# Score operands reloaded by SyncE in line with the ring tiles, and the value stage's means and the order behind it rearranged

## The chip, the cores and the metric

The kernel runs on all 8 cores of one Trainium2 chip, one program, each core on its own 1,024 of the 8,192 tokens. The metric is the device time in microseconds of the slowest core, the median over runs.

## The reference

One adaLN layer: attention across the heads of each token, then a feed-forward block with ternary weights.

```python
mod = (silu(c) @ wmod).reshape(1, 6, 1, -1)       # sa, ca, ga, sb, cb, gb; ga, gb kept >= 0.25 in size
h = layernorm(x) * (1 + ca) + sa
q, k = split(h @ Wq.T) * SCALE, split(h @ Wk.T)   # 32 half heads of 64
v = (h @ Wv.T)                                    # 16 heads of 128
att = softmax(einsum('bnqd,bnkd->bnqk', q, k))    # 32x32 for each token
diff = att[:, :, :16, :16] - lam * att[:, :, 16:, 16:]
out = rms_norm(einsum('bnah,bhnd->bnad', diff, v)) * (1 - LAM_INIT)
x = x + ga * (out.reshape(b, n, 2048) @ Wo.T + bo)
h = layernorm(x) * (1 + cb) + sb
# weight_quant(w): round(w / mean(abs(w))) clipped to -1..1, times mean(abs(w))
gate, up = bitlinear(h, w_gate), bitlinear(h, w_up)
x = x + gb * bitlinear(fwht(silu(gate) * up), w_down)
```

## The kernel before

Each core runs its stages in order: layer statistics and modulation vectors, 32 steps of query and key projection, 64 value blocks with the per-token scores of four groups of heads woven in, the attention values, the output projection in 32 steps, then the feed-forward. A matrix product is three bf16 products (high and low parts). All float32 weights come through one ring of four 1 MB tiles: "W" tiles are projection weights, "G" tiles are rows of wmod, "M" tiles are feed-forward weights that ScalarE reads only for mean(abs(w)), 192 in all, "F" tiles are the same weights read again to be quantised. SyncE issues the ring's loads in the order of `ring_order`, each when the tile four places ahead has been used. The projected queries and keys are spilled to DRAM (qscr, kscr); `qk_load` brings a group's 4 MB back into Q2 and K2, and `scores(i, ...)` uses them after blocks 5 to 12, 19 to 26, 33 to 40 and 47 to 54. Q2 and K2 have one buffer each, so a reload can begin only when the scores of the group before are done. ScalarE is a single stream of evictions, spills, high parts, means and exponentials, in the order in which they stand in the program.

Of the kernel before, what the change touches and what calls it, by code (L numbers as in the profile page):

```python
# [44 lines left out]
def build_program():  # L45
# [321 lines left out]
    for s in range(32):  # L367
        ring_order.append(("W", s + 2))
        for j in range(2):
            ring_order.append(("G", 32 + 2 * s + j))  # L370
            ring_order.append(("M", nm))
            nm += 1
    VB_MEANS = [(2, 3)[b % 2] if b < 28 else 1 for b in range(32)]
    for b in range(32):
        if b % 4 in (0, 1) and b < 28:
            ring_order.append(("W", 34 + 2 * (b // 4) + b % 4))
        for j in range(VB_MEANS[b]):
            ring_order.append(("M", nm))
            nm += 1
    ring_order += [("W", 48), ("W", 49)]  # L380
    WO_MEANS = [(1 if u < 10 else 2) for u in range(32)]
    WO_CONV = {30: (0, 1), 31: (2, 3)}
    for u in range(32):
# [56 lines left out]
        return arena(128 + 8 * (pos[("F", t)] % NRING), 1024).bitcast(I16)  # L440


    S0 = (5, 19, 33, 47)
    SMB = {}
    for i in range(4):
        SMB[(S0[i] + 5) // 2] = (i, 0)
# [116 lines left out]
    def sp_prog(q):  # L563
        q.dma_start(out=CST[:], in_=cst[:]).then_inc(cst_ld, 16)
        for part in range(4):
            q.dma_start(
                out=X[:, part * 4096:(part + 1) * 4096].rearrange("p (c t) -> p c t", t=1024),
                in_=xT[part * 512:(part + 1) * 512, :].rearrange("(c p) t -> p c t", p=128)
            ).then_inc(x_ld[part], 16)

        q.wait_ge(x_ld[0], 16)
        q.dma_start(out=XR, in_=xT[0:128, 512:1024]).then_inc(x_ld[0], 16)

        def ring_free(n):
            if n < NRING:
                return
            pk, pi = ring_order[n - NRING]
            if pk == "W":
                q.wait_ge(whi_done, pi + 1)
                q.wait_ge(wlo_done, pi + 1)  # L580
            elif pk == "M":
                q.wait_ge(mean_done, pi + 1)
            elif pk == "F":
                q.wait_ge(clip_done, pi + 1)
            elif pi < 16:
                q.wait_ge(gemv_done, pi + 1)
            elif pi < 32:
                q.wait_ge(gemvp_done, pi - 15)
            else:
                q.wait_ge(gemv_done, pi - 15)  # L590

        def ring_load(n):
            kind, i = ring_order[n]
            ring_free(n)
            q.dma_start(out=ring(n), in_=ring_src(kind, i)).then_inc(ring_ld[n % NRING], 16)

        def tg_load(j):
            q.dma_start(out=tgu8(j), in_=tG[j * 128:(j + 1) * 128, :]).then_inc(tg_ld[j % 8], 16)

        for rn in range(fbase + 4):  # L600
            ring_load(rn)
        for n in range(NU):
            if n < NAB:
                for t in FPLAN[n]:
                    ring_load(fbase + t)
            if n == NAB - 2:
                for i in range(4):
                    q.wait_ge(tst_done[i], 32 * 4)
                q.wait_ge(u_done, NAB - 2)
                for j in range(4):  # L610
                    tg_load(j)
            if n == NAB:
                q.wait_ge(clip_done, 192)
                for i in range(8):
                    q.wait_ge(spill_done[i], 32 * 2)
                q.dma_start(out=U0[:, 0:8192], in_=uscr[0:128, 0:8192]).then_inc(uq_ld[0], 16)
                q.wait_ge(u_done, NAB)
                for j in range(4, 8):
                    tg_load(j)
            if NAB < n < NU and 2 * (n - NAB) + 7 < 32:  # L620
                q.wait_ge(u_done, n)
                tg_load(2 * (n - NAB) + 6)
                tg_load(2 * (n - NAB) + 7)
            if n == NAB + 2:
                for i in range(8):
                    q.wait_ge(spill_done[i], 32 * 3)
                q.wait_ge(fsp_done[0], 32)
                for c2 in range(2):
                    q.dma_start(
                        out=U0[:, 8192:16384].rearrange(  # L630
                            "p (g x) -> p g x", g=2)[:, :, c2 * 2048:(c2 + 1) * 2048],
                        in_=uscr[0:128, 8192:16384].rearrange(
                            "p (g x) -> p g x", g=2)[:, :, c2 * 2048:(c2 + 1) * 2048]
                    ).then_inc(uq_ld[1 + c2], 16)

        def wd_load(i):
            if i >= 64:
                return
            if i >= 3:
                q.wait_ge(dn_done, i - 2)  # L640
            q.dma_start(out=WDT[i % 3],
                        in_=tD[(i % 16) * 128:(i % 16 + 1) * 128, :]).then_inc(wd_ld[i % 3], 16)

        for i in range(4):
            q.wait_ge(dst_done[i], 16 * (NB // 4))
        q.wait_ge(fsp_done[0], 32)
        q.wait_ge(fsp_done[1], 96)
        wd_load(0)
        q.wait_ge(u_done, NU)
        for i in range(1, 64):  # L650
            wd_load(i)
# [100 lines left out]
    def act_prog(s_):  # L752
# [34 lines left out]
        def mean(m):  # L787
            ring_wait(s_, "M", m)
            sl = ring_slot("M", m)
            s_.activation(sl, sl, AF.Abs, accum_out=redp[:, m:m + 1]).then_inc(mean_done, 1)  # L790
# [37 lines left out]
                    s_.wait_ge(qks_done[d], 32 * (11 if d < 2 else 10))  # L828
            s_.activation(vev(b), vbank(b), AF.Copy).then_inc(vev_done, 1)

        def qk_load(i):
            for j, (dst, src) in enumerate(((Q2, qscr), (K2, kscr))):
                for par in range(2):
                    wp = 2 * i + par
                    s_.dma_start(
                        out=dst[64 * par:64 * par + 64, :],
                        in_=src[wp * 256:(wp + 1) * 256, :].rearrange("(d a) x -> d (a x)", a=4)
                    ).then_inc(qk_ld[2 * j + par], 16)

        def vg_load(u):  # L840
            s_.dma_start(
                out=vgr(u).rearrange("p (g e) -> p g e", e=128),
# [26 lines left out]
        for s in range(32):  # L869
            w_hi(s + 2)  # L870
            for j in range(2):
                if s >= 1:
                    qk_evict(s - 1, j)
                mean(m)
                m += 1
            if s >= 1:
                qk_spill(s - 1)
# [25 lines left out]
        for b in range(32):  # L903
            if b == 0:
                qk_evict(31, 0)
                qk_evict(31, 1)
                qk_spill(31)
            else:
                v_evict(b - 1)
            if b >= 28:  # L910
                v_spill(b - 1)
            if b == 1:
                s_.wait_ge(mvsum_done, 6)
                qk_load(0)
            if b % 4 in (0, 1) and b < 28:
                w_hi(34 + 2 * (b // 4) + b % 4)
            if b in SMB:
                if SMB[b][1] == 1 and SMB[b][0] < 3:
                    s_.wait_ge(score_done, 2 * SMB[b][0] + 2)
                    qk_load(SMB[b][0] + 1)  # L920
                sm_exp(*SMB[b])
            if b >= 29:
                for j in range(4 * (b - 29), 4 * (b - 28)):
                    av_slot(j)
            for j in range(VB_MEANS[b]):
                mean(m)
                m += 1
            if b == 28:
                s_.wait_ge(score_done, 8)
                s_.wait_ge(vs_done[0], 16 * 10)  # L930
                s_.wait_ge(vs_done[1], 16 * 9)
                s_.wait_ge(vs_done[2], 16 * 9)
                for u in range(3):
                    vg_load(u)
            if 1 <= b < 28:
                v_spill(b - 1)
        v_evict(31)
        v_spill(31)
        w_hi(48)
        for d in range(3):  # L940
            s_.wait_ge(vs_done[d], 16 * (11 if d < 2 else 10))
        vg_load(8)
        w_hi(49)
        s_.wait_ge(dt_done, 16)
        for part in range(2):
# [2 lines left out]
                in_=xT[part * 1024:(part + 1) * 1024, 0:512].rearrange("(f p) t -> p f t", p=128)  # L948
            ).then_inc(xp_ld, 16)

        for j in range(NAVIN, AVX):
            av_slot(j)


        def wo_bias(u):
# [480 lines left out]
    def dve_prog(v):  # L1436
# [77 lines left out]
        def w_lo(w):  # L1514
            v.wait_ge(whi_done, w + 1)
            v.tensor_tensor(wlo(w), ring_slot("W", w), whi(w),  # L1516
                            op=ALU.subtract).then_inc(wlo_done, 1)
# [106 lines left out]
        for b in range(32):  # L1624
            if b % 4 in (0, 1) and b < 28:
                w_lo(34 + 2 * (b // 4) + b % 4)
            if b == 1:
                mv_final(5)
            if b in SMB:
                sm_front(*SMB[b])  # L1630
            if b - 1 in SMB:
                sm_back(*SMB[b - 1])
            if b == 28:
                bd(0)
                bd(1)
            if b >= 29:
                for j in range(4 * (b - 29), 4 * (b - 28)):
                    av_slot(j)
        w_lo(48)
        w_lo(49)  # L1640
        for j in range(NAVIN, AVX):
            av_slot(j)

        def x2_make(u):
# [509 lines left out]
```

## Time and profile before

| | value |
|---|---|
| median time | 3287.8 us |
| lowest, highest of 3 runs | 3286.93, 3421.05 us |
| the profiled execution's own time | 3300.79 us |
| its span, slowest core (all cores 3262.6 to 3299.2) | 3299.2 us |

```profile
## 1 busy us (share of the span) xinstructions
PE 3071.5 (93%) x18884; PEld 1778.7 (54%) x19068; DVE 1805.1 (55%) x1812; ACT 1322.9 (40%) x1238; POOL 152.9 (5%) x224
## 2 busy tenths in 40 slices
PE   6899999999899898699998899999999998989999
...
PEclk9889999999999899899999999999999999999999
DMA  9879597979999995658998888779979873775854
...
## 4 chain that ended last, share of the span: by engine, by line
PE 64%; DMA 17%; DVE 7%; DVEq 4%; ACT 4%; issue 3%; ACTq 1%; SPq 0%; POOL 0%; POOLq 0%
```

The first part gives each engine's busy time over the whole span. The second cuts the span into 40 slices of about 82 us, each digit a tenth: the value stage is slices 11 to 16. The last gives the shares of the chain of work that ended last.

### The profile page before, as it was taken

The page shows a single profiled execution, that of the slowest core. Times are in us where ns is not written, and L with a number is a line of the kernel's source. Part 1 is how long each engine was busy: PE and PEld are TensorE (multiplying, and loading weights), DVE is VectorE, ACT ScalarE, POOL GpSimd, SP SyncE. Part 2 cuts the span into 40 slices and gives each one's busy share as a digit, 9 for nine tenths or more (in the row PEclk, how much of TensorE's full clock was granted, in tenths as well). Part 3 has the DMA queues.
Part 4 walks back from the last instruction along what each step waited for, and adds up shares of the span by engine and source line. Part 5 has one row for each costly group of instructions (what it writes and reads, how often), then busy time and mean ns, then how long its engine had stood idle before and what let it go on. Part 6 is the DMA issues. An engine that isn't in the chain of part 4 may idle for free.

```text
span 3299.2 us, 48253 instructions; the slowest of 8 cores (3262.6 to 3299.2 us)
## 1 busy us (share of the span) xinstructions
PE 3071.5 (93%) x18884; PEld 1778.7 (54%) x19068; DVE 1805.1 (55%) x1812; ACT 1322.9 (40%) x1238; POOL 152.9 (5%) x224
## 2 busy tenths in 40 slices
PE   6899999999899898699998899999999998989999
PEld 3234444444688777454443444444444443878888
DVE  4753232323132225654666876576666687988851
ACT  2343232323356553356776555554554502011100
POOL 0000000000000000000001110001001010000000
PEclk9889999999999899899999999999999999999999
DMA  9879597979999995658998888779979873775854
GB/s 315 264 250 304 184 309 230 305 235 304 266 279 307 290 285 177 194 204 291 312 317 279 302 258 285 261 233 302 297 250 297 257 271 102 262 240 197 275 179 145
DMA packets 192576, 850.70 MB, mean 258 GB/s; under 512 B 16480, under 2 KB 73824, under 8 KB 110816
## 3 DMA queue, kind: packets, MB, share of 16 engines
q1 hardware_dynamic: 97552, 680.06, 65.0%
q10 hardware_dynamic: 70800, 83.63, 9.0%
q0 software_dynamic: 24000, 83.90, 6.7%
q8 instruction: 155, 2.54, 0.3%
q14 instruction: 69, 0.57, 0.1%
HBM read 746.87 MB, written 100.66 MB: 257 GB/s over the span
## 4 chain that ended last, share of the span: by engine, by line
PE 64%; DMA 17%; DVE 7%; DVEq 4%; ACT 4%; issue 3%; ACTq 1%; SPq 0%; POOL 0%; POOLq 0%
PE PS L1158 20%; PE PS L1355 20%; PE PS L1417 7%; PE PS L1315 5%; PE PS L1198 4%; DMA AR<-wuP 4%; DMA AR<-wP 3%; PE PS L1365 3%; DMA AR<-kscr 2%; DMA AR<-wgP 2%; DMA AR<-wmP 2%; PE PS L1124 2%; DMA AR<-wdP 1%; DVEq L2016 1%; ACT AR L992 1%
## 5 line engine op out<-in xcount | busy, mean ns | idle before, releaser
L1355 PE MATMUL PS<-AR 128*128 128x512 bf16 x4010 | 903.2, 382 | 10.9 <-ACT AR L959 4.6
L1355 PEld LDWEIGHTS PS<-AR 128*128 128x128 bf16 (+1 forms) x4096 | 403.0, 98 | 539.0 <-issue 91.4
L1158 PE MATMUL PS<-AR 128*128 128x512 bf16 x3008 | 672.1, 383 | 16.1 <-ACT AR L864 9.1
L790 ACT ACTIVATE AR<-AR 128x2048 f32<-128x2048 f32 x192 | 379.4, 1979 | 388.2 <-DMA AR<-wgP 236.3
L1158 PEld LDWEIGHTS PS<-AR 128*128 128x128 bf16 x3072 | 302.5, 99 | 384.3 <-issue 28.7
L1417 PE MATMUL PS<-AR 128*128 128x256 bf16 x4096 | 462.9, 277 | 29.0 <-DVE AR L1942 16.9
L1516 DVE TENSOR_TENSOR AR<-AR 128x2048 bf16<-128x2048 f32 x80 | 184.9, 2313 | 535.1 <-ACT AR L785 534.9
L1417 PEld LDWEIGHTS PS<-AR 128*128 128x128 fp8e4 x4096 | 405.8, 99 | 85.5 <-issue 33.5
L992 ACT ACTIVATE AR<-AR,ppt 128x2048 int16<-128x2048 f32 x192 | 377.5, 1991 | 86.8 <-DMA AR<-wgP 39.9
L1198 PE MATMUL PS<-AR 128*128 128x256 bf16 x3072 | 353.8, 278 | 1.6 <-DVE AR L1516 1.6
L1315 PE MATMUL PS<-AR 128*128 128x512 bf16 x1502 | 336.6, 382 | 7.4 <-ACT AR L959 5.6
L1198 PEld LDWEIGHTS PS<-AR 128*128 128x128 bf16 x3072 | 303.5, 100 | 42.6 <-issue 1.7
L1315 PEld LDWEIGHTS PS<-AR 128*128 128x128 bf16 x1536 | 151.0, 99 | 187.2 <-issue 13.4
L1046 ACT ACTIVATE AR<-AR 128x512 f32<-128x512 f32 x128 | 80.6, 630 | 399.3 <-DVE AR L1999 399.2
L1461 DVE SCALAR_TENSOR_TENSOR AR<-AR,CST 128x2048 f32<-128x2048 f32 x75 | 176.3, 2351 | 116.8 <-DMA AR<-wmP 113.6
L785 ACT ACTIVATE AR<-AR 128x2048 bf16<-128x2048 f32 x80 | 155.2, 1940 | 202.6 <-DMA AR<-wP 153.5
L1088 ACT ACTIVATE AR<-AR 128x4096 f32<-128x4096 f32 x16 | 57.9, 3620 | 321.2 <-DVE AR L1866 317.3
L1365 PE MATMUL PS<-AR,CST 128*128 128x512 f32 x256 | 135.5, 612 | 30.3 <-DVE AR L1978 30.3
L1999 DVE TENSOR_TENSOR AR<-PS,AR 128x512 f32<-128x512 f32 x128 | 87.9, 687 | 95.9 <-PE PS L1355 95.9
L1978 DVE TENSOR_TENSOR AR<-AR,PS 128x512 f32<-128x512 f32 x128 | 87.6, 684 | 92.6 <-PE PS L1355 87.4
L1780 DVE TENSOR_SCALAR AR<-AR 128x2048 bf16<-128x2048 int16 x96 | 67.1, 700 | 60.7 <-ACT AR L992 60.3
L658 POOL DMA_DIRECT2D x2scr<-AR x32 | 17.5, 546 | 1731.9 <-DVE AR L1652 1731.9
(170 smaller groups left out, 2207.5 us busy)
## 6 DMA issues: line engine op xcount, KB each, us to landing
AR<-wgP SPq DMA_DIRECT2D x128, 1024.0 KB, 10.1
AR<-wuP SPq DMA_DIRECT2D x128, 1024.0 KB, 11.3
AR<-wdP SPq DMA_DIRECT2D x128, 1024.0 KB, 10.2
AR<-wmP SPq DMA_DIRECT2D x96, 1024.0 KB, 11.5
AR<-wP SPq DMA_DIRECT2D x80, 1024.0 KB, 10.7
AR<-tD SPq DMA_DIRECT2D x64, 1024.0 KB, 6.1
AR<-uscr ACTq DMA_DIRECT2D x12, 2048.0 KB, 23.2
tD<-AR POOLq DMA_DIRECT2D x64, 256.0 KB, 9.5
```

Source lines behind the costliest of these rows:

```text
L785: s_.activation(whi(w), ring_slot("W", w), AF.Copy).then_inc(whi_done, 1)
L790: s_.activation(sl, sl, AF.Abs, accum_out=redp[:, m:m + 1]).then_inc(mean_done, 1)
L992: s_.activation(stage16(t), ring_slot("F", t), AF.Identity, scale=ppt[:, col:col + 1]).then_inc(conv_done, 1)
L1158: mm = t.matmul(bank, wt[:, ci * 128:(ci + 1) * 128], HH[:, half, q, ci, :], start=(k == 0), stop=(k == 47))
L1198: mm = t.matmul(vbank(b)[:, (tb % 2) * 256:(tb % 2) * 256 + 256], HH[:, tb // 4, q, ci, (tb % 4) * 128:(tb % 4) * 128 + 128], wt[:, (ci % ...
L1315: mm = t.matmul(pbk[u % 2], wt[:, ci * 128:(ci + 1) * 128], mv[:, ci * 512:(ci + 1) * 512], start=(k == 0), stop=(k == 47))
L1355: mm = t.matmul(bank[:, :], w[:, ci * 128:(ci + 1) * 128], H2Q[h][:, ci * 512:(ci + 1) * 512], start=(ci == 0), stop=(ci == 15))
L1365: t.matmul(pbk[hbn(n)], hadt, vt(n), start=True, stop=True).then_inc(had_done, 1)
L1417: mm = t.matmul(pbk[i % 4][:, 0:256], w[:, kk * 128:(kk + 1) * 128], zpart(qi, g, c)[:, x * 256:(x + 1) * 256], start=(c == 0 and g == 0 a ...
L1461: v.scalar_tensor_tensor(acc, w, cfm[:, ci:ci + 1], acc, op0=ALU.mult, op1=ALU.add).then_inc(gemv_done, 1)
L1516: v.tensor_tensor(wlo(w), ring_slot("W", w), whi(w), op=ALU.subtract).then_inc(wlo_done, 1)
L1999: v.tensor_tensor(gt(n), gbank[n % 2][:, :], GS[:, h * 512:(h + 1) * 512], op=ALU.mult).then_inc(scale_done, 1)
```

## The change

- `qk_load` moves from ScalarE's program to SyncE's, word for word. SyncE calls it at four places between ring tiles: ahead of the tiles of value step 2 for group 0, and ahead of those of steps 8, 15 and 22 for groups 1 to 3. SyncE first waits for the spills and for `mvsum_done` (group 0) or for the scores of the group before (groups 1 to 3).
- The means of value steps 0 to 27 go from two and three in turn to two each: 74 in the stage become 60. One more mean stands in every fourth of the 32 projection steps (8 in all), and 6 are put behind W tiles 48 and 49, one in each of the attention slots 14 to 19.
- Behind the value stage, attention slots 12 and 13 of ScalarE and VectorE are put ahead of the high and low parts of W tiles 48 and 49.

```diff
@@ the ring's order
             ring_order.append(("M", nm))
             nm += 1
-    VB_MEANS = [(2, 3)[b % 2] if b < 28 else 1 for b in range(32)]
+        if s % 4 == 3:
+            ring_order.append(("M", nm))
+            nm += 1
+    S0 = (5, 19, 33, 47)
+    RELOAD_B = {2: 0}
+    for i in range(1, 4):
+        RELOAD_B[(S0[i - 1] + 8) // 2 + 2] = i
+    RELOAD = {}
+    VB_MEANS = [2 if b < 28 else 1 for b in range(32)]
     for b in range(32):
+        if b in RELOAD_B:
+            RELOAD[len(ring_order)] = RELOAD_B[b]
...
     ring_order += [("W", 48), ("W", 49)]
+    for j in range(6):
+        ring_order.append(("M", nm))
+        nm += 1
@@ sp_prog
+        def qk_load(i):
+            for j, (dst, src) in enumerate(((Q2, qscr), (K2, kscr))):
+                for par in range(2):
+                    wp = 2 * i + par
+                    q.dma_start(
+                        out=dst[64 * par:64 * par + 64, :],
+                        in_=src[wp * 256:(wp + 1) * 256, :].rearrange("(d a) x -> d (a x)", a=4)
+                    ).then_inc(qk_ld[2 * j + par], 16)
+
         for rn in range(fbase + 4):
+            if rn in RELOAD:
+                i = RELOAD[rn]
+                if i == 0:
+                    for d in range(3):
+                        q.wait_ge(qks_done[d], 32 * (11 if d < 2 else 10))
+                    q.wait_ge(mvsum_done, 6)
+                else:
+                    q.wait_ge(score_done, 2 * i)
+                qk_load(i)
             ring_load(rn)
@@ act_prog
+            if s % 4 == 3:
+                mean(m)
+                m += 1
             if s >= 1:
                 qk_spill(s - 1)
...
-            if b == 1:
-                s_.wait_ge(mvsum_done, 6)
-                qk_load(0)
             if b % 4 in (0, 1) and b < 28:
                 w_hi(34 + 2 * (b // 4) + b % 4)
             if b in SMB:
-                if SMB[b][1] == 1 and SMB[b][0] < 3:
-                    s_.wait_ge(score_done, 2 * SMB[b][0] + 2)
-                    qk_load(SMB[b][0] + 1)
                 sm_exp(*SMB[b])
...
         v_spill(31)
+        av_slot(12)
         w_hi(48)
         for d in range(3):
             s_.wait_ge(vs_done[d], 16 * (11 if d < 2 else 10))
         vg_load(8)
+        av_slot(13)
         w_hi(49)
...
-        for j in range(NAVIN, AVX):
+        for j in range(NAVIN + 2, AVX):
             av_slot(j)
+            if j < 20:
+                mean(m)
+                m += 1
@@ dve_prog
+        av_slot(12)
         w_lo(48)
+        av_slot(13)
         w_lo(49)
-        for j in range(NAVIN, AVX):
+        for j in range(NAVIN + 2, AVX):
             av_slot(j)
```

## Rows read from the trace of the kernel before

**Rows 1.** Timeline of TensorE; columns: start, length, engine, line, tiles, [idle before].
```profile
903.98 1.47 PE L1224 MATMUL PS<-AR 64*32 64x32 f32 x64 [10.64 <-DMA AR<-kscr]
...
993.64 1.50 PE L1224 MATMUL PS<-AR 64*32 64x32 f32 x64 [3.13 <-DMA AR<-kscr]
...
1097.47 1.47 PE L1224 MATMUL PS<-AR 64*32 64x32 f32 x64 [16.05 <-DMA AR<-kscr]
...
1190.04 1.50 PE L1224 MATMUL PS<-AR 64*32 64x32 f32 x64 [5.49 <-DMA AR<-kscr]
...
1338.15 1.09 PE L1255 MATMUL PS<-CST,AR 128*128 128x128 f32 x4 [16.18 <-DVE AR L1589]
```

**Rows 2.** Busy time of each engine by stretch, with granted clock and DMA share.
```profile
600.00:800.00 200.00, 198.83 (x917) 92.61 (x935) 63.53 (x29) 65.45 (x66) 0.00 (x0) 0.99 0.88 278
...
1000.00:1100.00 100.00, 83.95 (x1167) 74.37 (x1166) 27.36 (x40) 53.95 (x51) 0.00 (x0) 0.92 1.00 291
```

**Rows 3.** Timeline of ScalarE behind the value stage.
```profile
1334.84 0.60 ACT L895 ACTIVATE AR<-PS 128x512 f32<-128x512 f32 x1 [4.40 <-issue]
```

More of the change, by code:

```diff
@@ L440, in stage16 @@
         return arena(128 + 8 * (pos[("F", t)] % NRING), 1024).bitcast(I16)
-    S0 = (5, 19, 33, 47)
     SMB = {}
@@ L829, in v_evict @@
             s_.activation(vev(b), vbank(b), AF.Copy).then_inc(vev_done, 1)
[L831 to L838, printed above, removed]
         def vg_load(u):
```

## The prediction

> The kernel is bound by TensorE, and in the value stage TensorE stops for nothing but the score operands: four waits for the reload of kscr, 10.64, 3.13, 16.05 and 5.49 us, 35.3 us together [rows 1]. There the 16 DMA engines are busy all the time (share 1.00 at 291 GB/s), and the granted clock falls to 0.92, against 0.99 in the projection [rows 2]. Up to now a reload shares the DMA engines with ring tiles that SyncE keeps issuing. The change puts it into that same queue, with no new tile behind it until it is issued. SyncE then stands waiting for the scores while its tiles land, so 4 MB at about 291 GB/s take an estimated 15 us; the next scores are seven value blocks away. I expect the last three waits to go and the first to shrink to 0 to 4 us: 33 us saved. Without the stops the blocks behind them run less at the lower clock: 4 us more, an estimate from the two clock shares.
>
> Behind the stage TensorE waits 16.18 us [rows 1], because ScalarE comes to the square of slot 12 only at 1334.84 [rows 3], behind a weight tile, a spill's landing and two issues. With slots 12 and 13 first, part of this moves to the wait behind slot 13: I count 9 us saved. Six means then stand in that serial chain, which gives back 2 to 6 us; I take 4. The eight extra tiles in the projection use DMA time that is free (share 0.88, [rows 2]), at no cost. Nothing behind changes, so the gain is carried to the end.
>
> Sum: 33 + 4 + 9 - 4 = 42 us, 3246 us.
>
> It ends slower if the extra projection tiles hold up weight tiles, 8 at an estimated 4 us, if the ring, stopped at each reload, starves ScalarE's evictions, and if the means behind the stage cost their full length: some 3305 us.
>
> I predict 3246 us, range 3228 to 3270. Faster by over 2%: 0.06; within 2%: 0.92; slower by over 2%: 0.02.

## The result, and the profile after

The changed kernel took 3267.67 us (median of 6 runs, lowest 3265.55) beside 3286.93 us for the lowest and 3361.3 us for the median of 6 runs of the kernel before. The ratio is 0.9922, 95% interval 0.9904 to 0.9939: some 26 us faster (0.78% of 3287.8), clear of noise and inside the 2% that count as the same. In some executions the cores of one half of the chip run at a lower granted clock and the kernel takes up to 3625.58 us; the ratio leaves these out, so it isn't the ratio of the two medians. The profiled execution took 3267.73 us. The median lies in the range that was forecast; the gain is 26 us where 42 were forecast.

From the page of the changed kernel, the parts that answer to those shown of before:

```profile
## 1 busy us (share of the span) xinstructions
PE 3073.6 (94%) x19068; PEld 1772.9 (54%) x19068; DVE 1806.2 (55%) x1812; ACT 1317.8 (40%) x1238; POOL 153.5 (5%) x224
## 2 busy tenths in 40 slices
PE   7889999999999997899988999999999997989899
...
PEclk9889999999999998999999999999999998999999
DMA  9879698989999986769997898799899874876854
...
## 4 chain that ended last, share of the span: by engine, by line
PE 68%; DMA 12%; DVE 8%; DVEq 4%; ACT 4%; issue 3%; ACTq 1%; SPq 0%; another core or an unknown queue 0%; POOL 0%; POOLq 0%
```

TensorE is busy for about the same time as before (3073.6 us; 3071.5 before, with 184 matmul records missing) in a span that is 33 us shorter on the slowest core, and the DMA share of the chain that ended last falls from 17% to 12%.

The timeline of TensorE, changed kernel, slowest core (start, length, ..., [idle before <- releaser]), its waits between 865 and 1325 us of more than 2 us. They answer to [rows 1]:

```profile
899.01 1.48 PE L1248 MATMUL PS<-AR 64*32 64x32 f32 x64 [7.12 <-DMA AR<-kscr]
...
1282.40 1.08 PE L1279 MATMUL PS<-CST,AR 128*128 128x128 f32 x4 [5.85 <-DVE AR L1613]
1289.32 1.08 PE L1279 MATMUL PS<-CST,AR 128*128 128x128 f32 x4 [4.13 <-DVE AR L1613]
1300.12 1.08 PE L1279 MATMUL PS<-CST,AR 128*128 128x128 f32 x4 [8.01 <-DVE AR L1613]
1313.45 1.09 PE L1279 MATMUL PS<-CST,AR 128*128 128x128 f32 x4 [8.44 <-DVE AR L1613]
...
1321.46 1.09 PE L1279 MATMUL PS<-CST,AR 128*128 128x128 f32 x4 [2.78 <-DVE AR L1613]
```

The last three waits for a reload are gone and the first is 7.12 us on this core. Over all eight cores the waits for kscr were 33.5 us in the mean before and are 2.9 now. One wait of the value stage does not stand in [rows 1]. Late in the stage of the kernel before, TensorE also waited for the value operands (vscr), here on core 0:

```profile
1268.43 2.04 PE L1244 MATMUL PS<-AR 128*128 128x128 f32 x8 [9.04 <-DMA AR<-vscr]
```

That is 8.5 us in the mean of the cores, and it is gone in the changed kernel. Behind the value stage the kernel before had more than the one wait of 16.18 us, core 0 again:

```profile
1347.75 1.08 PE L1255 MATMUL PS<-CST,AR 128*128 128x128 f32 x4 [6.81 <-DVE AR L1589]
1355.14 1.09 PE L1255 MATMUL PS<-CST,AR 128*128 128x128 f32 x4 [2.87 <-DVE AR L1589]
1362.53 1.09 PE L1255 MATMUL PS<-CST,AR 128*128 128x128 f32 x4 [3.14 <-DVE AR L1589]
```

With these and one of 1.88 us it waited 30.9 us there. The five waits of the changed kernel shown above, 3 to 8 us each, come to 29.2 us: the long wait was spread out and hardly made less. The stretches that answer to [rows 2], core 7 of the changed kernel, the first over its second half only:

```profile
700.00:800.00 100.00, 100.00 (x473) 46.96 (x471) 31.79 (x15) 29.54 (x30) 0.00 (x0) 0.98 0.89 274
1000.00:1100.00 100.00, 100.00 (x1455) 88.74 (x1455) 30.27 (x44) 49.82 (x51) 0.00 (x0) 1.00 0.95 290
```

Between 1000 and 1100 us, inside the value stage, TensorE is now busy all the time at a granted clock of 1.00, which is its upper level of 2.4 GHz, where core 0 of the kernel before was at 0.92 with stops.

Where each stage begins and ends can be read from the first and last start of its own line's matmuls. The view of one source line gives them; here core 0, value blocks and output projection, kernel before:

```profile
L1198 PE MATMUL PS<-AR x3072: 269/273/421, 856.6 to 1318.6; 128*128 128x256 bf16 x192
```

and the changed kernel:

```profile
L1222 PE MATMUL PS<-AR x3072: 272/273/421, 861.6 to 1272.5; 128*128 128x256 bf16 x192
...
L1339 PE MATMUL PS<-AR x1536: 376/379/634, 1327.1 to 1694.9; 128*128 128x512 bf16 x192
```

So on core 0 the value stage went from 462.0 to 410.9 us, and from its last matmul to the first of the output projection it takes 54.6 us. Done for every core and averaged over the eight:

| stage | before, us | after, us | difference |
|---|---|---|---|
| start to first value block | 856.7 | 858.6 | +1.9 |
| value stage | 456.3 | 410.0 | -46.3 |
| from there to the output projection | 48.6 | 54.3 | +5.7 |
| output projection | 365.7 | 366.2 | +0.5 |
| from there to the last gate or up matmul of the feed-forward | 1047.9 | 1053.4 | +5.5 |
| from there to the end | 510.5 | 512.7 | +2.2 |
| span, mean of the cores | 3285.8 | 3255.1 | -30.7 |

The value stage gains 46 us, and nearly a third of it, 13.9 us, is given back in the stages behind it. The experiments take up three questions: which part of the change gains the 46 us; why the stretch behind became longer; and whether the 8 us behind the output projection belong to the change.

### The profile page after: what moved, and what is told of

Same layout as the page of the kernel before. It is cut to its first block, busy times and chain, and to the rows that moved or that the text cites. A ratio compares the mean times of both kernels' runs of the same rounds, so it can differ in the third digit from the quotient of the medians.

```text
span 3266.2 us, 48440 instructions; the slowest of 8 cores (3241.7 to 3266.2 us)
## 1 busy us (share of the span) xinstructions
PE 3073.6 (94%) x19068; PEld 1772.9 (54%) x19068; DVE 1806.2 (55%) x1812; ACT 1317.8 (40%) x1238; POOL 153.5 (5%) x224
## 4 chain that ended last, share of the span: by engine, by line
PE 68%; DMA 12%; DVE 8%; DVEq 4%; ACT 4%; issue 3%; ACTq 1%; SPq 0%; another core or an unknown queue 0%; POOL 0%; POOLq 0%
PE PS L1182 20%; PE PS L1379 19%; PE PS L1222 9%; PE PS L1441 7%; PE PS L1339 5%; DMA AR<-wdP 3%; PE PS L1389 2%; DMA AR<-wgP 2%; DMA AR<-wuP 2%; DMA AR<-wmP 2%; PE PS L1148 2%; ACT AR L1016 2%; PE PS L1248 1%; DMA AR<-uscr 1%; DVEq L2042 1%
## 5 line engine op out<-in xcount | busy, mean ns | idle before, releaser
L1182 PE MATMUL PS<-AR 128*128 128x512 bf16 x3072 | 677.4, 383 | 11.7 <-ACT AR L886 8.5
L1441 PE MATMUL PS<-AR 128*128 128x256 bf16 x4096 | 461.8, 276 | 34.3 <-DVE AR L1968 17.1
L1222 PE MATMUL PS<-AR 128*128 128x256 bf16 x3072 | 345.3, 274 | 0.0
L1339 PEld LDWEIGHTS PS<-AR 128*128 128x128 bf16 x1536 | 150.6, 98 | 186.8 <-issue 11.7
```

Of the source, the lines that this page charges most:

```text
L1182: mm = t.matmul(bank, wt[:, ci * 128:(ci + 1) * 128], HH[:, half, q, ci, :], start=(k == 0), stop=(k == 47))
L1222: mm = t.matmul(vbank(b)[:, (tb % 2) * 256:(tb % 2) * 256 + 256], HH[:, tb // 4, q, ci, (tb % 4) * 128:(tb % 4) * 128 + 128], wt[:, (ci % ...
L1339: mm = t.matmul(pbk[u % 2], wt[:, ci * 128:(ci + 1) * 128], mv[:, ci * 512:(ci + 1) * 512], start=(k == 0), stop=(k == 47))
L1441: mm = t.matmul(pbk[i % 4][:, 0:256], w[:, kk * 128:(kk + 1) * 128], zpart(qi, g, c)[:, x * 256:(x + 1) * 256], start=(c == 0 and g == 0 a ...
```

## The experiments

Chips and executions differ. In six of the nine traces one or two pairs of cores come to the first value block 25 to 59 us later than the others, with a granted clock of 0.90 or 0.93 up to there where the others have 0.96. The verdicts below therefore rest on the length of each stage, mean of the eight cores, taken as above, and a ratio is given only where one was measured. Four kernels ran on a second chip, three on a third; each has one trace. The kernel before, traced twice, differs by 10.4 us in the value stage and 5.4 us in the last column from one chip to the other, the changed one by 0.3 and 3.1.

| kernel | chip | value stage | to output projection | output projection's end to the end |
|---|---|---|---|---|
| before | 1 | 456.3 | 48.6 | 1558.4 |
| changed | 1 | 410.0 | 54.3 | 1566.0 |
| reload on SyncE alone | 2 | 435.0 | 48.4 | 1555.4 |
| means moved alone | 2 | 422.2 | 52.9 | 1554.1 |
| changed, without the six means | 2 | 407.8 | 43.8 | 1556.6 |
| changed, old order behind the stage | 2 | 407.2 | 54.0 | 1560.2 |
| changed, six means read 64 columns | 3 | 408.9 | 53.4 | 1564.9 |
| before | 3 | 445.9 | 46.3 | 1553.0 |
| changed | 3 | 409.7 | 53.9 | 1562.9 |

### Only the reload moves

```diff
-        if s % 4 == 3:
-            ring_order.append(("M", nm))
-            nm += 1
...
-    VB_MEANS = [2 if b < 28 else 1 for b in range(32)]
+    VB_MEANS = [(2, 3)[b % 2] if b < 28 else 1 for b in range(32)]
...
-    for j in range(6):
-        ring_order.append(("M", nm))
-        nm += 1
```

Each diff here is against the changed kernel. ScalarE's and VectorE's programs follow, with the old order of slots 12 and 13, so nothing but the reload differs from the kernel before.

> Only the reload moves to SyncE; the means (two and three in turn) and the order behind the value stage stay as before. Theory: what removes the waits is the reload's place in SyncE's own queue, with the ring held back until it is issued. Then the value stage, 456.3 us before and 410.0 us after the change (mean of the cores), falls to 410 to 420 us, TensorE's waits on the reload to 10 us or less in total, the stage between the last value block and the output projection stays at 44 to 54 us (48.6 before), and the kernel takes some 35 us less than before, 0.989 of its time. Rival: what removes them is the 14 MB fewer of ring tiles in a stage whose DMA engines were full. Then the value stage stays at 440 to 456 us and the ratio at 0.995 to 1.0.

Measured: value stage 435.0 us, between the two forecasts; the stretch behind it 48.4, as expected. No ratio was measured; two cores of the traced execution started the value stage some 59 us late, and it took 3325.24 us. The waits of TensorE on core 0, from 850 to 1300 us (us in total, times, longest):

```profile
PE PS L1234 <- DMA AR<-kscr: 12.2, 2, 6.7
PE PS L1254 <- DMA AR<-vscr: 7.6, 1, 7.6
PE PS L1208 <- DVE AR L1526: 4.0, 1, 4.0
```

The waits for kscr, 22 to 36 us a core in the kernel before on the other two chips, fall to 9.8 in the mean: the reload's place alone takes most of them away, as the theory has it. But with 14 more ring tiles than in the changed kernel the DMA engines are still busy 0.90 of the stage (0.91 before, 0.87 after the change), and other waits stay: for the value operands (vscr, 4.9 us in the mean, 8.5 and 5.5 in the two traces of the kernel before) and for a weight tile's low part (line 1526). The theory that the place alone brings the stage to 410 us falls.

### Only the means move

```diff
-            if rn in RELOAD:
-                i = RELOAD[rn]
...
-                qk_load(i)
...
+            if b == 1:
+                s_.wait_ge(mvsum_done, 6)
+                qk_load(0)
...
+                if SMB[b][1] == 1 and SMB[b][0] < 3:
+                    s_.wait_ge(score_done, 2 * SMB[b][0] + 2)
+                    qk_load(SMB[b][0] + 1)
```

SyncE no longer reloads, ScalarE does as before. The order of slots 12 and 13 is the old one too, so nothing but the means differs from the kernel before.

> The means move as in the change (8 to the projection, 6 behind W tiles 48 and 49), but ScalarE issues the reload and the order behind the stage is the old one. Theory (place in the queue): the reload still shares the DMA engines with ring tiles that go on being issued, so most of the 35 us of waits stays: value stage 435 to 452 us. Rival (load): 14 tiles fewer let ring and reload through together; value stage 410 to 425 us. Both: the stretch behind it is 54 us or more, since six means are in it without the new order.

Measured: value stage 422.2 us, where the rival (the load) expected 410 to 425; ratio to before 1.0032, interval 0.9971 to 1.0093, so no gain of the whole kernel is shown; four cores of the trace started the value stage late, by some 27 and 56 us. The stretch behind it is 52.9, a little under the 54 or more that both readings expected. The same view, core 0:

```profile
PE PS L1243 <- DMA AR<-kscr: 15.3, 3, 10.7
```

The waits for kscr are 13.0 us in the mean of the cores, so neither half removes them alone; together they leave 2 to 3 us. TensorE's waits for vscr, which the reload's place left at 4.9 us, are gone from the value stage here; 3.6 us of them stand behind it. What follows: the two halves work on the same waits for kscr, and those for vscr in the stage go with the load. Against before (446 to 456 us on two other chips) the reload's place gives 11 to 21 us, the 14 tiles fewer 24 to 34 us, both together 36 to 46 us. The first of these is hardly more than the 10 us between the two traces of the kernel before.

### The changed kernel without the six means

```diff
-    for j in range(6):
-        ring_order.append(("M", nm))
-        nm += 1
...
             av_slot(j)
-            if j < 20:
-                mean(m)
-                m += 1
...
-                v.tensor_reduce(redp[:, 194:195], redp[:, 128:192], axis=AX.X,
+                v.tensor_reduce(redp[:, 194:195], redp[:, 128:186], axis=AX.X,
```

> The changed kernel without the six means behind W tiles 48 and 49: they and their ring tiles are left out altogether, so the third weight mean is taken over 58 of 64 tiles. Theory: the six tiles' loads run against the loads of xT and of the value operands that ScalarE issues there, and its stream stands in those issues (23 us of them after, 14 us before), besides 1.9 us for each mean; so the stretch between the last value block and the output projection falls from 54.3 us to 36 to 44 us, and the kernel by 8 to 15 us against the changed one (ratio to before 0.988 to 0.990). Rival: the new order of slots 12 and 13 itself lengthens the stretch by bringing the blocked issues forward; then it stays at 50 us or more.

This kernel leaves out six of the 192 means and their loads, so it does less work than the reference. Measured: the stretch behind the value stage is 43.8 us, 10.5 less than with them, at the upper edge of what the theory expected; ratio to before 0.9871, interval 0.9825 to 0.9918, a little more gain than expected. The difference shows in ScalarE's timeline. Changed kernel, core 7 (ACTq is the issue of a DMA from ScalarE's stream):

```profile
1277.95 0.60 ACT L920 ACTIVATE AR<-PS 128x512 f32<-128x512 f32 x1 [2.96 <-DMA vscr<-AR]
...
1279.12 5.92 ACTq L967 DMA_DIRECT2D AR<-xT  x1
...
1288.01 9.07 ACTq L863 DMA_DIRECT2D AR<-vscr  x1
...
1297.18 0.21 ACT L914 ACTIVATE rmst<-rmst 128x4 f32<-128x4 f32 x1 [7.61 <-issue]
...
1303.08 7.32 ACTq L863 DMA_DIRECT2D AR<-vscr  x1
```

Without the six, core 7:

```profile
1272.56 5.87 ACTq L964 DMA_DIRECT2D AR<-xT  x1
...
1281.21 4.91 ACTq L860 DMA_DIRECT2D AR<-vscr  x1
...
1292.13 0.37 ACTq L860 DMA_DIRECT2D AR<-vscr  x1
```

An issue that otherwise takes 0.37 us takes 5 to 9 us, and the square root (line 914) that TensorE's next transposition hangs on stands behind it. Between the last value matmul and the first of the output projection, issues longer than 0.7 us come to 22.4 us a core with the six means, 11.6 without, 11.9 in the kernel before. The difference, 10.8 us, is as large as that of the stretch. But six means of 1.95 us are also 11.7 us of ScalarE's own time, so this run alone doesn't tell loads from reads; the one with short reads below does.

### The changed kernel with the old order

```diff
-        av_slot(12)
         w_hi(48)
...
-        av_slot(13)
         w_hi(49)
...
-        for j in range(NAVIN + 2, AVX):
+        for j in range(NAVIN, AVX):
             av_slot(j)
-            if j < 20:
+            if 14 <= j < 20:
```

VectorE's program likewise.

> The changed kernel with the old order behind the value stage: slots 12 and 13 stand behind W tile 49 and the issue of xT again, the six means stay in slots 14 to 19. Theory: the new order saves some 9 us and the six means hide it, so the stretch between the last value block and the output projection is 60 to 66 us against 54.3, and the ratio 0.994 to 0.996. Rival (the new order gains nothing or costs): 50 to 56 us, ratio 0.992 or less.

Measured: 54.0 us against 54.3; ratio 0.9915, interval 0.9872 to 0.9959. The rival holds: beside the six means the new order gains nothing. TensorE's timeline, core 4:

```profile
1284.15 1.09 PE L1277 MATMUL PS<-CST,AR 128*128 128x128 f32 x4 [13.79 <-DVE AR L1611]
1293.48 1.09 PE L1277 MATMUL PS<-CST,AR 128*128 128x128 f32 x4 [6.53 <-DVE AR L1611]
```

The long wait is back, 13.79 us, but the long issues are 13.3 us a core instead of 22.4. Without the six means the new order is worth 4.6 us (48.4 with the reload moved alone, 43.8 in the kernel without the six). Seen the other way, the six means cost 10.5 us in the new order and 5.6 us in the old one (48.4 to 54.0), where the long issues grow by only 2.2 us (11.1 to 13.3); so the long issues are as large as the cost in the new order and not in the old one. There TensorE itself also waits for the value operands behind the value stage, 3.7 us a core, which it doesn't with the reload moved alone, nor in the changed kernel.

### The six means read only 64 of 2048 columns

```diff
-        def mean(m):
+        def mean(m, cols=2048):
             ring_wait(s_, "M", m)
-            sl = ring_slot("M", m)
+            sl = ring_slot("M", m)[:, 0:cols]
...
             if j < 20:
-                mean(m)
+                mean(m, 64)
```

> The changed kernel, whose six means behind W tiles 48 and 49 read only 64 of the 2048 columns of their tile: all six tiles are loaded as before, ScalarE's 1.95 us for each is nearly gone. Theory (loads): the six tiles' transfers hold up the transfers of xT and of the value operands, so ScalarE still stands 20 to 23 us in issuing them (22.4 us in the changed kernel, 11.7 without the six) and the stretch between the last value block and the output projection stays at 50 to 54 us (54.3 and 43.8). Rival (ScalarE's own time, 6 x 1.95 = 11.7 us in a serial chain): the stretch falls to 43 to 46 us.

Measured: 53.4 us. ScalarE's timeline, core 7:

```profile
1309.87 0.26 ACT L821 ACTIVATE AR<-AR 128x64 f32<-128x64 f32 x1
...
1310.80 8.51 ACTq L863 DMA_DIRECT2D AR<-vscr  x1
...
1325.32 7.28 ACTq L863 DMA_DIRECT2D AR<-vscr  x1
```

The reads have shrunk to 0.26 us and the stretch is as long as before within 1 us; the long issues are 24.4 us a core, 2 us more. With the loads left in, taking out ScalarE's time gains next to nothing: the six tiles' loads are enough to cost what the six means cost.

### Before and changed on one chip

> The kernel before, beside the changed one on the same chip. The stretch from the end of the output projection to the end took 1558 us before and 1566 us after the change in the first two traces (mean of the cores), though no line of it was changed. If the change causes it (cores closer together in time, or another place of its loads), this trace has some 8 us less in that stretch than the changed kernel on this chip. If it is the spread from one chip and execution to another, the two are within 3 us.

> The changed kernel again, on the chip of the kernel before. Both readings: value stage 46 us shorter than before, the stretch behind it 5 us longer, as in the first traces; projection 0 to 2 us longer. If the 8 us behind the output projection come from the change, the ratio is 0.992 again; if they are spread, it lies nearer to the sum of the other stages, 39 us, or 0.988.

Measured, changed against before on that chip: value stage -36.2 us, where 46 were expected, the stretch behind it +7.6, output projection +2.3, and from its end to the end +9.9 (1553.0 to 1562.9). The difference in the value stage comes from the kernel before, whose waits for kscr were 26.8 us a core here and 33.5 on the first chip. Up to the first value block the six cores that weren't late take 0.6 us more. The reading as spread allowed 3 us, and both chips have the loss with one sign (7.6 and 9.9 us), so it belongs to the change; its size is less sure, as the kernel before alone differs by 5.4 us between the chips. No ratio came from this pair, so that part of the expectation stays open. In this stretch TensorE's clock is the same (0.976 before and 0.974 after on the first chip, 0.978 and 0.975 here); its waits grow, from 71.0 to 78.5 us on the first chip and from 68.5 to 75.2 here. What became slower is the arrival of the feed-forward's tiles. ScalarE's line that takes them up, core 7, kernel before (busy, mean ns | idle before, releasers):

```profile
L992 ACT ACTIVATE AR<-AR,ppt 128x2048 int16<-128x2048 f32 x192 | 376.7, 1990 | 65.0 <-DMA AR<-wgP 30.3 <-DMA AR<-wuP 19.6 <-DMA AR<-wdP 8.9
```

and changed:

```profile
L1016 ACT ACTIVATE AR<-AR,ppt 128x2048 int16<-128x2048 f32 x192 | 378.1, 1992 | 100.1 <-DMA AR<-wgP 46.5 <-DMA AR<-wuP 34.7 <-DMA AR<-wdP 12.3
```

In the mean of the cores ScalarE's idle time before these grows from 66 to 87 us, for the same tiles. What differs is how far apart in time neighbouring cores (0 and 1, 2 and 3, 4 and 5, 6 and 7) are. At the end of the output projection the pairs are 17 to 23 us apart in the kernel before and 2 to 7 us in the changed one; in the first two traces 11 to 17 and 3 to 8. Over all nine traced executions, 72 cores:

| distance to the neighbour there | cores | from there to the end, mean (lowest, highest) |
|---|---|---|
| under 5 us | 20 | 1566.2 (1554, 1577) |
| 5 to under 10 us | 18 | 1560.4 (1552, 1566) |
| 10 us or more | 34 | 1554.1 (1545, 1561) |

The same holds inside the five traces of kernels that have both the new reload and the moved load (40 cores: 1566.7, 1560.4 and 1553.0 us), so it isn't only the difference between two programs. Still this is an association and not an experiment: no kernel held the pairs apart or together on purpose.

## Why the prediction was near in the value stage and wrong behind it

The forecast was 42 us of gain; 26 us were measured (ratio 0.9922, interval 0.9904 to 0.9939). The main cause of the outcome: TensorE's waits for the reloaded score operands (kscr) in the value stage went from 33.5 to 2.9 us a core. With 8.5 us of waits for the value operands and 6.7 us of time at a lower clock that went too, the value stage became 46 us shorter. Some 14 us of that were given back behind it, in the first pair of traces, mainly by two effects that the forecast priced wrongly or left out. The two steps that failed are the order and the six means in the stretch behind the value stage, and "nothing behind changes".

- The waits for the reload, four of them, 35.3 us on the core that was read: forecast to shrink to 0 to 4 us, saving 33. They fell by 30.6 us in the mean of the cores. Right in size. The reason was only half right. The forecast put it down to the reload's place in SyncE's queue; with the reload moved alone the waits were still 9.8 us and the value stage 435.0 us, and with only the means moved 13.0 us and 422.2 us, against 2.9 us and 410.0 with both. The stage, whose DMA engines were 0.91 busy, needed both: the transfer in its place, and 14 tiles fewer beside it. The share of 1.00 that the forecast read holds for 1000 to 1100 us and not for the stage. The Trainium skill, "DMA: Bandwidth & Descriptors", section "Issuing engines are not separate DMA queues", says that transfers issued by different engines run on the same 16 DMA engines and interleave; by that, moving the issue adds no bandwidth and can only change who is served first. The trace with the reload moved alone agrees: the DMA engines were still busy 0.90 of the stage.
- "TensorE stops for nothing but the score operands": not so. It also waited for the value operands (vscr), 9.04 us on the core that was read and 8.5 us in the mean of the cores. With only the means moved these waits are gone from the stage (3.6 us of them stand behind it), with only the reload moved 4.9 us stay, and with both none. The forecast put them at nothing, so this part of the gain was luck.
- The lower clock behind each stop, 4 us: the value stage's time outside TensorE's idle time fell by 6.7 us (46.3 less 39.6 of idle time) as its granted clock rose from 0.946 to 0.991 in the mean. Right in kind, a little small.
- "I count 9 us saved" by putting two steps of the attention values, slots 12 and 13, ahead of the last two weight tiles' high and low parts: wrong. With the old order put back into the changed kernel the stretch between the value stage and the output projection was 54.0 us, with the new one 54.3. Without the six means the order is worth 4.6 us. The wait of 16.18 us was taken for something that goes away when its slot moves ahead; ScalarE's issues of xT (the layer's input) and of the value operands, in which its stream stands, only come into the next slots.
- The six means in that serial chain, "I take 4": too small by 6.5 us. They cost 10.5 us (43.8 us without them, 54.3 with). And not by ScalarE's reads, which the forecast priced: with reads of 64 columns in place of 2048 the stretch was still 53.4 us. Their loads meet ScalarE's own transfers, and ScalarE stands 22.4 us in issuing those, where it is 11.6 without the six. The forecast had read DMA time in the projection and none in this stretch, whose share of 0.68 rose to 0.89. These two terms together, order and means, were forecast to save 5 us and cost 5.7.
- The eight tiles in the query and key projection at no cost: nearly right. The first value block began 1.9 us later in the first pair of traces, and 0.6 us later on one chip on the six cores that weren't late.
- "Nothing behind changes, so the gain is carried to the end": wrong. The same code from the end of the output projection took 7.6 us more, and 9.9 us more when both kernels were traced on one chip. TensorE's waits there grew by 7.5 us in the first pair at the same clock, and ScalarE's idle time before the feed-forward's tiles went from 66 to 87 us on the one chip: they land later. How that comes about is open. On that chip, in the kernel before, neighbouring cores took unequal times for the value stage (438.1 and 452.4 us on cores 0 and 1, 408.0 and 407.8 in the changed one) and ran 17 to 23 us apart; now they run 2 to 7 us apart. In the first pair of traces they were 11 to 17 us apart before, but only 1 to 8 at the end of the value stage, so the reload waits aren't all of it. Over 72 cores traced, those within 5 us of their neighbour took 1566.2 us for this part and those 10 us or more away 1554.1. That a pair side by side asks for its tiles at the same moments is the likely reason, but no run separated it. The Trainium skill, "HBM Reference", section "Specifications (TRN2)", says that the two cores of a pair share the bandwidth of one memory domain; by that, this is where two such cores would meet, and the grouped times agree in sign.

The sum with what was measured: -46.3 + 5.7 + 1.9 + 0.5 + 5.5 + 2.2 = -30.5 us in the mean of the cores, in place of -42. That the total lay in the forecast range is in part luck: the value stage gave 9.3 us more than the 37 forecast for it, which made up for nearly half of the 20.8 us lost elsewhere. The 46.3 us are not firm either; with both kernels on one chip the value stage gained 36.2 us.

## What to carry to other kernels

A wait for a transfer in a stage whose DMA engines are nearly always busy has two handles, who goes first and how much else is in flight; try each alone before crediting one. When load is moved out of such a stage, price it where it lands by the transfers that it delays, above all those issued by an engine that also computes, and not only by the time of the instruction that consumes it: here the first cost 10.5 us and the second next to nothing. List every wait of the stage before saying what it stops for. And where a kernel runs on several cores, look at how far apart in time neighbouring cores are before and after the change: here they came closer together and code that nobody had touched took 8 to 10 us more, though the link between the two is not shown.

## What the runs showed of the hardware

- Issuing a DMA isn't always short. The same issue of a 0.5 MB read of vscr took 0.37 us or up to 10.43 us of ScalarE's stream, the longest in the stretch behind the issue of xT's 4 MB by the same engine (9.07 and 7.32 us on core 7, where the median of these reads from issue to landing is 7.4 us). The Trainium skill, "DMA: Bandwidth & Descriptors", section "Issuing engines are not separate DMA queues", calls the time to initiate a DMA "usually small relative to the DMA itself"; here long issues were 22.4 us of a stretch of 54.3, and the measurement decides.
- Six more 1 MB loads in that stretch raised the long issues from 11.6 to 22.4 us a core and the stretch from 43.8 to 54.3 us, whether ScalarE read the tiles in full or only 64 of their 2048 columns (53.4 us).
- Cores that were within 5 us of their neighbour took 1566.2 us from the end of the output projection to the end, cores 10 us or more away 1554.1 (72 cores, nine traces). This is an association; no run set the distance.
- Taking away TensorE's stops raised its granted clock in the value stage from 0.946 to 0.991 and brought 6.7 us beyond the stops themselves.
